# One of three parts of the first CIN layer as three float32r passes, its remainder made on VectorE, in an xDeepFM forward kernel

## The diff under test

- Part 0 of the three parts of the first layer is contracted in three float32r passes: high weights on high squares, low weights on high squares, high weights on low squares. Parts 1 and 2 stay float32.
- ScalarE makes the square of part 0 twice, in float32 and in float32r (`sq_hi`). VectorE subtracts them into `sq_lo`, once per step, after product 0. The weights are split once at the start.
- The pairs have new places: TensorE spreads numbers 2, 3, 6, 7, 8, 9 and DMA 0, 1, 4, 5, 10, 11, 12. Six products are left to the next step instead of four, and the fills of pairs 2 and 3 stand ahead of the first chunk of the first layer, where two fills of pairs stood behind it.
- In a spread pair the second field now holds rows 32 to 95 and the first the rest, so a DMA spread is three transfers instead of two, for the same bytes. The second layer's weights follow.
- Index and weight scratch moves to other buffers.

```diff
--- before.py
+++ after.py
@@ -24,6 +24,8 @@
 H = 64
 PAIRS = M // 2
 K1 = 3
+
+SPLIT = 1
 NU = PAIRS + K1
 F1N, F2N, F3N = 1024, 512, 256
 KD = 7
@@ -32,6 +34,16 @@
 LAST_K = LAST_E + ND
 GROUPS = B // CHUNK
 
+
+
+QUARTER = P // 4
+PAIR_ROWS = ((1, slice(QUARTER, 3 * QUARTER)), (0, slice(0, QUARTER)), (0, slice(3 * QUARTER, P)))
+
+
+def second_of_pair(p):
+    return int(QUARTER <= p < 3 * QUARTER)
+
+
 ACCS = [(0, m) for m in range(F1N // P)] + [(1, m) for m in range(F2N // P)] + [(2, m) for m in range(F3N // P)]
 LAYER_ROWS = (KD, F1N // P, F2N // P)
 HIDDEN = (F1N + F2N) // P
@@ -42,8 +54,8 @@
 PART = 16
 
 
-ORDER = [3, 10, 4, 0, 7, 11, 5, 1, 8, 2, 9, 12, 6]
-BY_PE = (3, 4, 7, 8, 9, 10)
+ORDER = [0, 1, 3, 10, 2, 11, 4, 7, 5, 8, 9, 12, 6]
+BY_PE = (2, 3, 6, 7, 8, 9)
 assert sorted(ORDER) == list(range(PAIRS))
 BY_DMA = tuple(n for n in range(PAIRS) if n not in BY_PE)
 
@@ -53,16 +65,16 @@
 
 STEP_WORK = (
     ("fill", (("K", 0), ("K", 1), ("K", 2))),
-    ("of_last", (9, 10, 11, 12)),
+    ("of_last", (7, 8, 9, 10, 11, 12)),
+    ("fill", (2, 3)),
+    ("first", 0),
     ("fill", (("T", 0), ("D", 0), ("D", 1))),
-    ("first", 0),
-    ("fill", (3, 4)),
-    ("of_this", (0, 1, 2)),
+    ("of_this", (0, 1)),
+    ("fill", (6, 7)),
+    ("of_this", (2,)),
     ("first", 1),
-    ("fill", (7, 8)),
-    ("of_this", (3, 4)),
-    ("fill", (9, 10)),
-    ("of_this", (5, 6, 7, 8)),
+    ("fill", (8, 9)),
+    ("of_this", (3, 4, 5, 6)),
 )
 LEFT = STEP_WORK[1][1]
 SL_DEEP = 2
@@ -167,7 +179,6 @@
         cw2 = sb("cw2", [P, 1])
         sc3 = sb("sc3", [P, 3])
         bias_out = sb("bias_out", [P, 1])
-        orow = sb("orow", [P, CHUNK])
         bias1 = sb("bias1", [P, 1])
         bias2 = sb("bias2", [P, 1])
 
@@ -176,12 +187,17 @@
 
         def at_start(n, first_col, pattern, **sizes):
             return sum2[:, first_col:first_col + n].rearrange(pattern, **sizes)
+
+        def weights_at_start(first_col):
+            return sum1[:, first_col:first_col + K1 * P].rearrange("p (k o) -> p k o", k=K1)
 
         raw_idx = at_start(IDX_N, 0, "p (t m) -> p t m", m=M).bitcast(I32)
         field_base = at_start(IDX_N, IDX_N, "p (t m) -> p t m", m=M).bitcast(I32)
         wrapped = at_start(IDX_N, 2 * IDX_N, "p (t m) -> p t m", m=M)
-        w1a = at_start(K1 * P, 3 * IDX_N, "p (k o) -> p k o", k=K1)
-        w1b = at_start(K1 * P, 3 * IDX_N + K1 * P, "p (k o) -> p k o", k=K1)
+        w1a = weights_at_start(0)
+        w1b = weights_at_start(K1 * P)
+
+        idx_all = at_start(IDX_N, B - IDX_N, "p (t m) -> p t m", m=M).bitcast(I32)
         da = deep_t[0:M, 0:2, :].rearrange("p k b -> p (k b)")[:, 0:M * P]
         db = deep_t[0:M, 2:4, :].rearrange("p k b -> p (k b)")[:, 0:M * P]
         diag = deep_t[0:M, 4, 0:P]
@@ -191,7 +207,6 @@
         def sc(name, shape, dt=F32):
             return cin.enter_context(nc.sbuf_tensor(name, shape, dt))
 
-        idx_all = sc("idx_all", [P, TILES, M], I32)
         idx_stage = sc("idx_stage", [P, M], I32)
         emb = sc("emb", [P, 2 * PER_GROUP, ROW])
         halves = sc("halves", [P, D, 2, 2, PART], F32R)
@@ -199,6 +214,10 @@
         sel = sc("sel", [P, NU, P], F32R)
         w1s = sc("w1s", [P, K1, P])
         w2s = sc("w2s", [P, PAIRS, H])
+        w1_hi = sc("w1_hi", [P, SPLIT, P], F32R)
+        w1_lo = sc("w1_lo", [P, SPLIT, P], F32R)
+        sq_hi = [sc(f"sq_hi{k}", [P, COLS], F32R) for k in range(SPLIT)]
+        sq_lo = [sc(f"sq_lo{k}", [P, COLS], F32R) for k in range(SPLIT)]
         sq = [sc(f"sq{k}", [P, COLS]) for k in range(K1)]
         hp = [sc(f"hp{i}", [P, COLS]) for i in range(len(BY_PE))]
         xb = [sc(f"xb{i}", [P, COLS]) for i in range(len(BY_DMA))]
@@ -210,6 +229,7 @@
 
         x_hi = sb("x_hi", [P, KD, CHUNK], F32R)
         x_lo = sb("x_lo", [P, KD, CHUNK], F32R)
+        orow = sb("orow", [P, CHUNK])
         w_raw.append(sb("w_raw1", [P, F1N // P, P]))
         w_hi = [sb(f"w_hi{i}", [P, F1N // P, P], F32R) for i in range(2)]
         w_lo = [sb(f"w_lo{i}", [P, F1N // P, P], F32R) for i in range(2)]
@@ -250,6 +270,8 @@
         spread = [sem(f"spread{i}") for i in range(len(BY_DMA))]
         filled = sem("filled")
         squared = sem("squared")
+        sq_lowered = sem("sq_lowered")
+        w1_split = sem("w1_split")
         multiplied = sem("multiplied")
         contracted = sem("contracted")
         k_contracted = sem("k_contracted")
@@ -383,10 +405,10 @@
                 hold()
 
             def spread_by_dma(t, sl, i):
-                for f in range(2):
+                for f, parts in PAIR_ROWS:
                     first = (2 * ORDER[BY_DMA[i]] + f) * ROW + sl * STEP_D
                     row = x0_rows[bass.ds(t, 1), first:first + STEP_D, :].rearrange("t d b -> t (d b)")
-                    sp.dma_start(xb[i][H * f:H * f + H, :], row.to_broadcast([H, COLS])).then_inc(spread[i], 16)
+                    sp.dma_start(xb[i][parts, :], row.to_broadcast([parts.stop - parts.start, COLS])).then_inc(spread[i], 16)
 
             def tile(t, is_first, ahead):
                 for sl in range(STEPS):
@@ -535,6 +557,15 @@
 
             sum_linear(0)
 
+            def lower_squares(s):
+                for k in range(SPLIT):
+                    dve.wait_ge(squared, squared_by(s, k))
+                    nc.vector.tensor_tensor(sq_lo[k][:, :], sq[k][:, :], sq_hi[k][:, :], ALU.subtract).then_inc(sq_lowered, 1)
+
+            dve.wait_ge(w1_split, 1)
+            nc.vector.tensor_tensor(w1_lo[:, :, :], w1s[:, 0:SPLIT, :], w1_hi[:, :, :], ALU.subtract).then_inc(w1_split, 1)
+            lower_squares(-1)
+
             def tile(t, is_first, ahead):
                 for sl in range(STEPS):
                     s = t * STEPS + sl
@@ -542,6 +573,8 @@
                     for n in range(PAIRS):
                         if n == 0:
                             dve.wait_ge(xk_made, s * 2 + 2)
+                        if n == 1 and not (ahead == 0 and sl == STEPS - 1):
+                            lower_squares(s)
                         if n in BY_PE:
                             dve.wait_ge(filled, filled_by(t, sl, n, ahead))
                             if not start:
@@ -549,7 +582,7 @@
                             x = bc[slot_of(sl, n, ahead)]
                         else:
                             i = BY_DMA.index(n)
-                            dve.wait_ge(spread[i], s * 32 + 32)
+                            dve.wait_ge(spread[i], s * (16 * len(PAIR_ROWS)) + 16 * len(PAIR_ROWS))
                             x = xb[i]
                         nc.vector.tensor_tensor(product(n)[:, :], x[:, :], xk[sl % 2][:, :], ALU.mult).then_inc(multiplied, 1)
                         if n == 8 and sl == 1 and ahead > 0:
@@ -626,8 +659,12 @@
 
             def contract_k(c):
                 cols = slice(c * CHUNK, (c + 1) * CHUNK)
-                for k in range(K1):
-                    last = nc.tensor.matmul(xn[:, :], w1s[:, k, :], sq[k][:, cols], start=(k == 0), stop=(k == K1 - 1))
+                for k in range(SPLIT):
+                    for i, (w, x) in enumerate(((w1_hi, sq_hi[k][:, cols]), (w1_lo, sq_hi[k][:, cols]),
+                                                (w1_hi, sq_lo[k][:, cols]))):
+                        nc.tensor.matmul(xn[:, :], w[:, k, :], x, start=(k == 0 and i == 0), stop=False)
+                for k in range(SPLIT, K1):
+                    last = nc.tensor.matmul(xn[:, :], w1s[:, k, :], sq[k][:, cols], start=False, stop=(k == K1 - 1))
                 last.then_inc(k_contracted, 1)
 
             def contract(n):
@@ -682,6 +719,8 @@
                 spread_sum(k, k, x0t[0])
             pe.wait_ge(w1_step, 7)
             pe.wait_ge(squared, K1)
+            pe.wait_ge(w1_split, 2)
+            pe.wait_ge(sq_lowered, SPLIT)
             contract_k(0)
             pe.wait_ge(xn_read, 1)
             contract_k(1)
@@ -718,6 +757,7 @@
                         elif kind == "first" and not final:
                             if what == 0:
                                 pe.wait_ge(squared, squared_by(s, K1 - 1))
+                                pe.wait_ge(sq_lowered, s * SPLIT + 2 * SPLIT)
                             pe.wait_ge(xn_read, s * 2 + (2 + what))
                             contract_k(what)
                     if final:
@@ -803,7 +843,11 @@
                                      ACT.Copy).then_inc(deep_copied, 1)
 
             def square(k, slot):
-                nc.scalar.activation(sq[k][:, :], bc[slot][:, :], ACT.Square).then_inc(squared, 1)
+                if k < SPLIT:
+                    nc.scalar.activation(sq[k][:, :], bc[slot][:, :], ACT.Square)
+                    nc.scalar.activation(sq_hi[k][:, :], bc[slot][:, :], ACT.Square).then_inc(squared, 1)
+                else:
+                    nc.scalar.activation(sq[k][:, :], bc[slot][:, :], ACT.Square).then_inc(squared, 1)
 
             def read_xn(slot, sl, c):
                 cols = slice(c * CHUNK, (c + 1) * CHUNK)
@@ -823,6 +867,7 @@
```

(6 more changed lines are left out.)

## The program it belongs to

```python
emb = tables[feat_idx, sparse]                       # (2048, 26, 32)
xk = emb
for w, bb in ((conv1_w, conv1_b), (conv2_w, conv2_b)):
    hp = einsum('bhd,bmd->bhmd', xk, emb).reshape(-1, h * 26, 32)
    xn = sigmoid(einsum('oi,bid->bod', w, hp) + bb[None, :, None])
    xk = xn[:, :64]
    res.append(xn[:, 64:])
cin_out = concatenate(res, axis=1).sum(-1) @ cin_w + cin_b
h3 = tanh(tanh(tanh(deep_x @ W1 + b1) @ W2 + b2) @ W3 + b3)
out = linear_out + cin_out + h3 @ deep_w + deep_b + bias
```

## Where the time went without the edit

| | before |
|---|---|
| measured time, median of 3 | 1644.43 us (1643.06 to 1645.02) |
| profiled execution, its own time | 1645.66 us |
| its span | 1643.9 us |
| PE (TensorE matmul) busy | 1569.5 us, 95% |
| DVE (VectorE) busy | 1142.2 us, 69% |
| ACT (ScalarE) busy | 704.7 us, 43% |
| POOL (GpSimd) busy | 761.3 us, 46% |
| mean granted TensorE clock | 0.992 of full |
| chain that ended last | PE 94%; `contract` (L636) 45%, `contract_k` (L630) 21%, deep network (L750) 16% |

### One profiled run, no edit

The page is one execution under the profiler, slowest core; times in us unless marked ns, Lnnn a source line. Parts: engine busy times, 40 slices in busy tenths (PEclk is TensorE's granted clock), DMA queues, the critical chain, the costliest instruction groups (busy, mean ns, idle before and its releaser), DMA issues.

```text
span 1643.9 us, 23407 instructions
## 1 busy us (share of the span) xinstructions
PE 1569.5 (95%) x6840; PEld 682.2 (41%) x6840; DVE 1142.2 (69%) x992; ACT 704.7 (43%) x981; POOL 761.3 (46%) x631
## 2 busy tenths in 40 slices
PE   0599999999999999999999999999999997999998
PEld 0233333333333333333333333333333336787876
DVE  3187878787878787878787878787878783434432
ACT  1343444443434344444443444443434424544543
POOL 7647474757474746565655655665742010000000
PEclk9899999999999999999999999999999998999999
DMA  5588888888888888888888888888887762232231
GB/s 93 110 194 195 192 198 190 200 188 199 191 192 194 194 194 193 194 192 193 187 194 196 194 193 193 190 194 194 194 196 190 188 151 88 92 104 83 91 108 39
DMA packets 111802, 277.59 MB, mean 169 GB/s; under 512 B 26035, under 2 KB 46803, under 8 KB 111703
## 3 DMA queue, kind: packets, MB, share of 16 engines
q1 hardware_dynamic: 98456, 270.11, 66.6%
q0 software_dynamic: 13312, 7.06, 5.3%
HBM read 270.03 MB, written 7.04 MB: 169 GB/s over the span
## 4 chain that ended last, share of the span: by engine, by line
PE 94%; POOL 2%; DVE 1%; ACT 1%; issue 1%; DMA 0%; ACTq 0%; DVEq 0%; POOLq 0%
PE y L636 45%; PE xn L630 21%; PE bc L750 16%; PE bc L616 5%; PE bc L623 3%; PE bc L599 2%; POOL emb L443 2%; PE bc L608 1%; DVE xb L554 0%; ACT sq L806 0%; DVE hp L554 0%; DVE x_lo L563 0%; PE xn L767 0%; DMA sum<-sparse 0%; DMA emb<-table,idx_stage 0%
## 5 line engine op out<-in xcount | busy, mean ns | idle before, releaser
L554 DVE TENSOR_TENSOR hp<-bc,xk 128x1024 f32<-128x1024 f32 x384 | 448.8, 1218 | 266.5 <-PE bc L616 266.5
L554 DVE TENSOR_TENSOR xb<-xb,xk 128x1024 f32<-128x1024 f32 x448 | 580.1, 1351 | 24.5 <-ACT xk L811 24.5
L443 POOL DMA_INDIRECT emb<-table,idx_stage x416 | 493.2, 1186 | 145.9 <-issue 130.5
L636 PE MATMUL y<-xb,w2s 128*64 128x512 f32 x1792 | 423.6, 599 | 0.3 <-ACT r L816 0.3
L630 PE MATMUL xn<-sq,w1s 128*128 128x512 f32 x768 | 365.7, 613 | 5.3 <-ACT sq L806 3.1
L636 PE MATMUL y<-hp,w2s 128*64 128x512 f32 x1536 | 368.2, 600 | 0.0
L806 ACT ACTIVATE sq<-bc 128x1024 f32<-128x1024 f32 x192 | 182.9, 1026 | 261.2 <-PE bc L623 261.2
L810 ACT ACTIVATE xk<-xn,bias 64x512 f32<-64x512 f32 x128 | 87.3, 682 | 379.0 <-PE xn L630 379.0
L458 POOL TENSOR_TENSOR r<-r 128x512 f32<-128x512 f32 x96 | 148.8, 1550 | 143.9 <-ACT r L816 98.3
L630 PEld LDWEIGHTS xn<-sq,w1s 128*128 128x128 f32 x768 | 137.2, 192 | 183.9 <-issue 157.9
L636 PEld LDWEIGHTS y<-xb,w2s 128*64 128x64 f32 x1792 | 117.2, 136 | 214.6 <-issue 188.3
(11 more groups left out here) (63 smaller groups left out, 1056.7 us busy)
## 6 DMA issues: line engine op xcount, KB each, us to landing
xb<-x_rows SPq DMA_DIRECT2D x896, 256.0 KB, 4.9
w_raw<-W SPq DMA_DIRECT2D x32, 448.0 KB, 3.3
w_raw<-W SPq DMA_DIRECT2D x16, 512.0 KB, 3.3
emb<-table,idx_stage POOLq DMA_INDIRECT x416
x_rows<-deep_t SPq DMA_DIRECT2D x16, 384.0 KB
w_raw<-W SPq DMA_DIRECT2D x8, 256.0 KB, 2.7
hp<-select SPq DMA_DIRECT2D x2, 512.0 KB, 4.7
x_rows<-deep_t SPq DMA_DIRECT2D x16, 45.0 KB
```

Of the source, the lines that this page charges most:

```text
L443: nc.gpsimd.indirect_dma_start(out=emb[:, m, :], out_offset=None, in_=table, in_offset=bass.IndirectOffsetOnAxis(ap=idx_stage[:, m:m + 1], ...
L554: nc.vector.tensor_tensor(product(n)[:, :], x[:, :], xk[sl % 2][:, :], ALU.mult).then_inc(multiplied, 1)
L636: last = nc.tensor.matmul(y2[H * c:H * c + H, :], w2s[:, ORDER[n], :], src[:, c * CHUNK:(c + 1) * CHUNK], start=(n == 0), stop=(n == PAIRS ...
```

## Expected

TensorE was taken to bound the kernel where the change acts. The terms -19 + 9 + 2 made about -8 us, a little more if the late step is partly absorbed: 1634 us, 1620 to 1650 in 8 of 10 cases.

## On the chip

Slower: a run takes 1.9% more time than it did.

| | before | after |
|---|---|---|
| measured time, median | 1644.28 us (8 runs of the same session) | 1674.65 us (8 runs) |
| ratio | | 1.0187, 95% interval 1.0176 to 1.0199 |
| span of the profiled execution | 1643.9 us | 1674.4 us |
| PE busy | 1569.5 us, 95% | 1560.4 us, 93% |
| DVE busy | 1142.2 us, 69% | 1278.1 us, 76% |

What follows compares the result with a forecast made beforehand.

Steps and rivals of the forecast that it cites:

- TensorE's saving: First layer, part 0: three float32r passes save about 0.2 us per chunk, 0.4 per step; about -19 us over 64 steps.
- The 0.1 us taken back for the second chunk: First layer, second chunk: changing from float32 to float32r within its group was taken to cost 0.1 us.
- VectorE holds an ordinary step: Steps without deep turning: a fourteenth VectorE operation, about 1.2 us, makes some 17 us of work in 19.6, which fits.
- The prediction's rival: Every step: VectorE falls behind, ahead of TensorE twice, 0.5 us per step more, about 1660 us; slower by over 0.2%: 0.21.
- The turning step: Step with deep turning: GpSimd stretches VectorE's products, so the remainder ends 0.5 to 1 us late per tile, +8 to +14 us.
- The start: Kernel start-up: squares and subtractions there were put at about 2 us in the sum.
- The transfers in three pieces: DMA spreads of pairs: the three-piece transfers were taken to be off TensorE's path.
- a late step partly absorbed: Step with deep turning: its lateness might be partly absorbed, a little more gain than about -8 us, giving 1634 us.

## Afterwards

### Why the prediction was wrong

The forecast was 1634 us (1620 to 1650), faster; measured were 1674.65 us, 1.9% slower. In what follows, the turning step is the one step in four that also turns rows for the deep network, the others are ordinary steps, the two deep fills are the fills that this turning needs, and the remainder is VectorE's new subtraction, the square less its float32r half. A fill is TensorE spreading rows into one of three PSUM slots, which all fills use in turn; a sum fill spreads the sums of two fields, once per step. Pairs 2 and 3 are two pairs of fields that TensorE spreads so and VectorE multiplies.

**The main cause.** In the turning step TensorE waits for VectorE: the step takes 23.18 us, where 20.33 were due (the 20.70 us of before less the 0.37 that an ordinary step saved), 2.85 us more in each of 15, or 43 us. Three things make it together. The remainder is one more VectorE operation on SBUF ahead of the products of pairs 2 and 3; the new order makes the two deep fills reuse the PSUM slots of exactly these pairs; and GpSimd's subtractions and sums run in the same stretch and stretch six VectorE operations from 7.1 to 11.6 us. Take any one away and most of it is gone: without the remainder, and with the first layer in float32, the kernel took 1650.73 us (turning step 21.12); with the split kept and the order of before 1637.85 us (21.06); with GpSimd's subtractions cut to 14 elements 1635.91 us in one run (20.77); with the deep fills ahead of pairs 2 and 3 1642.16 us (21.43).

**TensorE's saving: right.** The prediction said 0.3 us per step (0.4 less 0.1), about 19 us. The ordinary step fell from 19.96 to 19.59 us. Over the 63 steps between the first and the last sum fill that is 23 us, all of which the other terms ate. With the new order and the first layer in float32 throughout the step took 19.90, so about 0.3 us belong to the three passes and 0.06 to the order. The 0.1 us taken back for the second chunk had no row behind it; measured, the first of three passes starts 0.34 us ahead of the second instead of 0.23, in both chunks.

**VectorE holds an ordinary step: right but for 0.2 us in one of three.** It works 16.7 of 19.6 us there (2.35 + 2.35 + 4.62 + 1.22 + 1.22 + 2.35 + 2.62) and TensorE does not wait. The prediction's rival, that VectorE falls behind in every step, at 1660 us, named the engine and the slots of pairs 2 and 3 but not the place: no lateness stands in the two steps ahead of the turning one, and the step behind it has about 0.2 us.

**The turning step: the step of the prediction that failed.** It had seen that GpSimd stretches VectorE there (five products from 5.75 to 9.38 us in the trace before) and that the remainder would be late, at 0.5 to 1 us per tile, +8 to +14 us (0.5 to 1 us in 15 tiles is 7.5 to 15). It priced that one wait, and put the wait for the slots of pairs 2 and 3 at nothing. Measured were 2.85 us per tile. Two errors lie in it. First, the stretch was taken from before as it stood, 3.6 us; with a sixth VectorE operation on SBUF in GpSimd's way it is 4.6 us, and the remainder came 1.83 us late. Second, the deep fills were not followed to their slots with the late VectorE: before, their slots came free with squares; now they wait for the products of pairs 2 and 3, which costs 1.0 us more. That second wait is the one that counts. With the remainder made one place earlier on VectorE (ahead of the step's first product) the wait for it vanished, and the step stayed at 23.18 us, all of the wait having gone to the deep fills; the kernel took 1671.47 us.

**The end of the CIN part: left out of the sum.** The last step of the two outer product (CIN) layers has no first layer to weave in and runs at VectorE's pace. With six products left over instead of four it takes 51.6 us from the last sum fill to the deep network instead of 45.8: +5.8 us. With the new order and the first layer in float32 it was 48.9, with the split in the order of before 45.5, so it goes with the order. Up to 3 us of the 5.8 are TensorE at half clock: behind the wait of 2.37 us for a slot the granted clock was 0.50 in this run, and four matmuls of the second layer took 1.97 us instead of 1.08. In the kernel with the new order and float32 the same wait of 2.37 us left the clock at full.

**The start: too dear by 2 us.** The prediction put 2 us on squares and subtractions at the start. They did not show: the first sum fill came at 53.3 us, before at 53.6.

**The transfers in three pieces** were put at nothing, and they were not tried by themselves: every kernel here but the one before has them. No wait of VectorE for one of them stands in the trace of the change. With the split in the order of before an ordinary step took 19.63 us, 0.33 less than before where 0.3 was forecast, so no cost of theirs shows; a small one is not excluded.

The forecast's sum was -19 + 9 + 2, which from 1644 us gives 1636; the 2 us down to 1634 were taken off for a late step partly absorbed, and nothing was absorbed. With the terms as measured the sum is about -23 (steps) + 43 (turning steps) + 3 (the step behind each) + 6 (end) + 2 (deep network, first tile and single longer steps), near the 30.5 us of the span.

### What to carry to other kernels

Give the step with extra work a timeline of its own, and put the new operation into it at the price that its neighbours pay there, not at the average: here one operation cost 1.22 us in three steps and 2.29 us in the fourth. When fills are moved in a ring of slots, write down for each fill who frees its slot now, and when that engine gets to it in the worst step; the fills that nobody meant to change (here the two deep ones) had inherited the latest products. And a wait named in the trace is not yet a price: move the work that it waits for by one place, and see whether the end moves or the wait only changes its name.

### What the hardware showed

**VectorE and GpSimd take turns, by whole operations.** A VectorE operation with both inputs in SBUF, beside GpSimd's elementwise operations, takes about 1.1 us more whatever its size: 2.29 instead of 1.22 us for 1024 columns, 1.23 us instead of 152 ns for 8 columns. GpSimd pays too: 1.17 us for 14 elements, and the 512 ns sum of 128 columns rose to 1096 ns in the mean after the change, probably as more of VectorE's operations stood in its way. Two products that read PSUM took 2.34 us also under GpSimd's work: with the remainder cut to 8 columns they ran from 764.51 us, beside a GpSimd sum that ended at 765.71. The Trainium skill, SBUF — State Buffer, section "Who interferes with whom", says that a VectorE instruction with two SBUF inputs contends with a GpSimd instruction that reads SBUF and that one with at most one SBUF input, outside the 2-port modes, does not; section "SBUF: two separate sides" says that the pair of ports is held for a whole instruction. The traces here agree, with the 1.23 us of the 8 column operation as the plainest sign.

**A wait of 2 us can halve TensorE's clock, or not.** The timeline of TensorE at the end of the CIN part after the change, and the table by stretches of the same place (columns: stretch, its length, busy time of PE, PEld, DVE, ACT and POOL, granted clock, DMA share, GB/s):

```profile
1370.78 1.08 PE L673 MATMUL y<-hp,w2s 128*64 128x512 f32 x4
1374.23 0.80 PE L649 MATMUL bc<-x0t,sel 32*128 32x512 f32 x4 [2.37 <-DVE hp L587]
1374.96 1.97 PE L673 MATMUL y<-hp,w2s 128*64 128x512 f32 x4
```

```profile
1371.00:1374.20 3.20, 0.86 (x4) 0.00 (x0) 3.20 (x4) 0.00 (x0) 0.00 (x0) 0.93 0.65 206
1374.20:1378.00 3.80, 3.77 (x12) 1.32 (x14) 3.80 (x4) 0.00 (x0) 0.00 (x0) 0.50 0.02 6
```

0.50 is 1.2 of 2.4 GHz. In the kernel with the deep fills moved ahead the same gap of 2.37 us came at the same place, and the clock stayed at 1.00 (its timeline: 1341.48, the four fill matmuls in 0.51 us instead of 0.80). With GpSimd's subtractions cut to 14 elements and with the remainder made ahead of product 0 the clock fell as after the change; with the new order and float32, and with the remainder short in the turning steps, it did not. The end of the CIN part took 48.6 to 48.9 us without the fall and 50.2 to 51.6 with it. The same showed at one place of one kernel: with the remainder ahead of product 0 TensorE waited 1.93 and 0.47 us at the deep fills in most turning steps, and in two of the 15 the clock fell behind it (0.66 in the mean of the 5 us from 779.00), for steps of 24.76 and 24.56 us instead of 23.18. After the change one of 15 did so, behind the wait of 1.74 us for the remainder (0.55 in the 3.7 us from 530.30), and took 24.00 us. What tells the cases apart stays open.
